# Macaron block on one core: the second attention runs on over chunk boundaries, x is split once, the first stage decodes two units per chunk

### What is the reference?

```
x += 0.5 * ffn0(layernorm(x))      # packed 4-bit weights, 256 -> 2048 -> 256, gelu
x += attn0(layernorm(x))           # 16 heads, causal
x += 0.5 * ffn0(layernorm(x))
x += 0.5 * ffn1(layernorm(x))      # 32 routed experts of 176, 2 shared
x += attn1(layernorm(x))           # the second attention
x += 0.5 * ffn1(layernorm(x))

def attn1(x):                      # x [8, 256, 256], 16 heads of 128
    q = rmsnorm(x @ wq.T + bq, gq); k = rmsnorm(x @ wk.T + bk, gk)   # norms over all 2048 channels
    v = x @ wv.T + bv
    # scores: q and its rolls by 1, 2, 4, 8 channels, mixed with w_mix, against
    # the keys at 16 shifts (0, +-1, +-2, +-4 ... +128), then softmax
    return out @ wo.T + bo
```

### What does the change do?

In the attention block the loop over chunks is written out, prologue and epilogue are left only at the two ends, and heads count on into the next chunk. x is split once, into `xn_high` and `xn_low` of all tokens. The Gram matmuls go two chunks ahead, the products one. In the first stage each chunk decodes two units, and the folded matrices have two buffers, stored later.

```diff
@@ dequantise_and_normalise, SyncE
-                    if u >= 5:
-                        store_folded(u - 5)
+                    if u == 6:
+                        store_folded(0)
...
-                store_folded(NCH - 1)
-                sp.wait_ge(m_stored, 16 * NCH)
+                for g in range(1, NCH):
+                    store_folded(g)
@@ ScalarE
+                take_square(0)
                 for c in range(NCH):
-                    take_square(c)
                     take_root(c)
-                    store(c)
+                    if c + 1 < NCH:
+                        signs(2 * c + 2)
                     if c >= 1:
                         take_high(c - 1)
-                    signs(c + 2)
+                    take_head(4 * c)
+                    store(2 * c)
+                    take_head(4 * c + 1)
+                    if c + 1 < NCH:
+                        signs(2 * c + 3)
+                        take_square(c + 1)
+                    take_head(4 * c + 2)
                     if c >= 1:
                         split_high(c - 1)
-                    for h in range(4 * c, 4 * c + 4):
-                        take_head(h)
-                store(NCH)
-                signs(NCH + 2)
+                    take_head(4 * c + 3)
+                    if c + 1 < NCH:
+                        store(2 * c + 1)
...
@@ VectorE
                     make_diag(c)
-                    take_bits(c + 2)
+                    if c + 1 < NCH:
+                        take_bits(2 * c + 2)
...
-                    take_values(c + 1)
+                    take_values(2 * c + 1)
...
+                        take_bits(2 * c + 3)
                     if c >= 1:
                         split_low(c - 1)
-                take_bits(NCH + 2)
+                    if c + 1 < NCH:
+                        take_values(2 * c + 2)
                 low_part(NCH - 1)
-                take_values(NCH + 1)
-                take_bits(NCH + 3)
-                take_values(NCH + 2)
-                take_values(NCH + 3)
@@ near_attention, Gram block, TensorE
                     forms(0)
+                    forms(1)
                     for c in range(NCH):
                         norms(c)
-                        if c + 1 < NCH:
-                            forms(c + 1)
+                        if c + 2 < NCH:
+                            forms(c + 2)
                         spread_norms(c)
@@ VectorE (GpSimd splits two chunks ahead in the same way)
+                    products(0)
+                    for c in range(NCH):
+                        if c + 1 < NCH:
+                            products(c + 1)
+                        invert_roots(c)
@@ attention block
+            prologue()
+            for c in range(NCH):
+                chunk_of_steps(c)
+            epilogue()
+
+        def later(c, m, b, by):
+            h = 4 * m + b + by
+            if isinstance(h, int) and h >= HEADS:
+                return None if isinstance(c, int) and c == NCH - 1 else (c + 1, h - HEADS)
+            return c, h
@@ GpSimd (ScalarE's xc_high goes likewise)
-                with pool.Fori(0, NCH) as c:
-                    take_low(c)
-                    program(pool, c, lambda c: None, step, lambda c: out_weights_low(c, HEADS - 1))
+                program(pool, lambda: None, step, lambda: out_weights_low(NCH - 1, HEADS - 1))
@@ TensorE
                 def step(c, m, b):
+                    nxt, new = later(c, m, b, 1), later(c, m, b, 2)
+                    if nxt:
+                        scores(*nxt, (b + 1) % 2)
+                    if new:
+                        keys(*new)
+                        values(*new, b % 2)
+                    turn_probs(c, 4 * m + b, b % 2)
+                    if new:
+                        queries(*new)
+                    if last_one(c, m, b):
+                        project_out(*last_one(c, m, b))
+                    context(c, 4 * m + b, b, bool(new))
@@ VectorE, in step
+                    if isinstance(h, int) and h == 1 and not (isinstance(c, int) and c == 0):
+                        add_chunk(c - 1)         # x += y + bias, before in the epilogue
```

More of the change, by code:

```diff
@@ L179, in _ @@
                                      ).then_inc(scale_in[b], 16)
-                store_folded(NCH - 1)
-                sp.wait_ge(m_stored, 16 * NCH)
+                for g in range(1, NCH):
+                    store_folded(g)
+                for b in range(2):
+                    sp.wait_ge(m_stored[b], 16 * (NCH // 2))
             @block.tensor
@@ L430, in _ @@
                 make_circ()
-                for h in range(8):
+                for h in range(4):
                     make_circ_g(h)
@@ L440, in _ @@
                         centre(c + 1)
-                    take_values(c + 1)
-                    if c < 2:
-                        for h in range(4 * c + 8, 4 * c + 12):
+                    take_values(2 * c + 1)
+                    if c + 1 < NCH:
+                        for h in range(4 * c + 4, 4 * c + 8):
                             make_circ_g(h)
+                        take_bits(2 * c + 3)
                     if c >= 1:
                         split_low(c - 1)
-                take_bits(NCH + 2)
+                    if c + 1 < NCH:
+                        take_values(2 * c + 2)
                 low_part(NCH - 1)
-                take_values(NCH + 1)
-                take_bits(NCH + 3)
-                take_values(NCH + 2)
-                take_values(NCH + 3)
                 split_low(NCH - 1)
@@ L2102, in near_attention @@
         two = lambda name, shape, dt=F32: [one(f"{name}{i}", shape, dt) for i in range(2)]
-        xc_high, xc_low = one("xc_high", [P, KT, CH], F32R), one("xc_low", [P, KT, CH], F32R)
+        x_high, x_low = (lambda c: k.xn_high[:, :, chunk(c)]), (lambda c: k.xn_low[:, :, chunk(c)])
         mask, vec, b_out = one("mask", [P, 2, SEQ]), one("vec", [P, 5, HEADS]), one("b_out", [P, KT])
@@ L2149, in forms @@
                                     hi, lo = form_high[:, side, w], form_low[:, side, w]
-                                    nc.tensor.matmul(out, hi, x_high[c % 2][:, kt], start=kt == 0, stop=False)
-                                    nc.tensor.matmul(out, hi, x_low[c % 2][:, kt], start=False, stop=False)
-                                    last = nc.tensor.matmul(out, lo, x_high[c % 2][:, kt], start=False, stop=kt == o)
+                                    nc.tensor.matmul(out, hi, x_high(c)[:, kt], start=kt == 0, stop=False)
+                                    nc.tensor.matmul(out, hi, x_low(c)[:, kt], start=False, stop=False)
+                                    last = nc.tensor.matmul(out, lo, x_high(c)[:, kt], start=False, stop=kt == o)
                             last.then_inc(form_done, 1)
@@ L2186, in take_high @@
                     def take_high(c):
[L2187 to L2191, removed]
+                        nc.scalar.activation(x_high(c), k.xn[:, :, chunk(c)], ACT.Copy).then_inc(xc_high_done, 1)
                     for c in range(NCH):
-                        if c + 1 < NCH:
-                            take_high(c + 1)
+                        take_high(c)
+                    for c in range(NCH):
                         if c:
@@ L2228, in _, with products @@
                                             ).then_inc(bias_step, 1)
-                    for c in range(NCH):
+                    def products(c):
                         for side in range(2):
@@ L2232, in _ @@
                             if c:
-                                dve.wait_ge(prods_added, 2 * c)
+                                dve.wait_ge(prods_added, 2 * (c - 1) + side + 1)
                             for o in range(KT):
@@ L2253, in take_low @@
                         pool.wait_ge(xc_high_done, c + 1)
-                        nc.gpsimd.tensor_tensor(x_low[c % 2][:], k.xn[:, :, chunk(c)], x_high[c % 2][:].bitcast(F32),
+                        nc.gpsimd.tensor_tensor(x_low(c), k.xn[:, :, chunk(c)], x_high(c).bitcast(F32),
                                                 ALU.subtract).then_inc(xc_ready, 1)
                     take_low(0)
+                    take_low(1)
                     for c in range(NCH):
-                        if c + 1 < NCH:
-                            take_low(c + 1)
+                        if c + 2 < NCH:
+                            take_low(c + 2)
                         if c:
@@ L2290, in near_attention, with program, chunk_of_steps, last_one @@
         y_added, scale_ready = name("y_added"), name("scale_ready")
[L2291 to L2298, removed]
-                for b in range(4):
[L2300 to L2306, removed]
+        QUADS = HEADS // 4
+        def program(eng, prologue, step, epilogue):
+            def chunk_of_steps(c):
+                for b in range(4):
+                    step(c, 0, b)
+                with eng.Fori(1, QUADS - 1) as m:
+                    for b in range(4):
```

(156 more changed lines are left out.)

90 lines of the change are left out of this document (23 added, 67 removed).

### Where does the old version spend its time?

One profiled execution on the slowest core, in us unless ns is written; L12 is line 12 of the kernel. 1 busy time (PEld: TensorE's weight loads), 2 busy tenths in 40 slices (PEclk: granted clock), 3 DMA queues, 4 the chain that ended last, 5 costly groups with the idle time before them and its releaser, 6 DMA issues. The chain is left out here.

```text
span 3023.6 us, 47803 instructions
## 1 busy us (share of the span) xinstructions
PE 2719.0 (90%) x13794; PEld 2233.5 (74%) x13794; DVE 1781.2 (59%) x2690; ACT 1422.3 (47%) x2946; POOL 758.4 (25%) x650
## 2 busy tenths in 40 slices
PE   6399988888989799988999987989999897899998
PEld 5388866777877588855787765978889795677776
DVE  4445546777868444555555544767767675645554
ACT  2244435666767444432333332656656564333333
POOL 1140002222222320000444323222222222033433
PEclk7699988999999899988999987999999998999999
DMA  5445531100101145525777731323223230577777
GB/s 168 172 135 194 192 118 30 34 29 28 36 28 36 49 158 195 191 89 151 241 246 240 244 122 44 98 75 95 84 90 95 86 98 25 144 233 242 240 242 225
DMA packets 226957, 396.34 MB, mean 131 GB/s; under 512 B 24968, under 2 KB 54152, under 8 KB 225928
## 3 DMA queue, kind: packets, MB, share of 16 engines
q1 hardware_dynamic: 223048, 386.55, 40.8%
q10 hardware_dynamic: 3840, 8.92, 0.8%
HBM read 327.31 MB, written 68.07 MB: 131 GB/s over the span
## 5 line engine op out<-in xcount | busy, mean ns | idle before, releaser
L900 POOL TENSOR_TENSOR acted_f<-acted_f,w_all_f 128x512 f32<-128x512 f32 x222 | 288.3, 1299 | 602.7 <-ACT acted_f L977 588.4
L2365 POOL TENSOR_TENSOR probs_a<-probs_a,inverse_a 128x512 f32<-128x512 f32 x128 | 130.7, 1042 | 460.0 <-DVE inverse_a L2611 460.0
L769 DVE TENSOR_TENSOR prod_f<-acted_f,banks 128x512 f32<-128x512 f32 x128 | 88.0, 687 | 237.2 <-ACT acted_f L734 237.1
L1016 DVE TENSOR_TENSOR h_tail_f<-prod_f,h_tail_f 48x512 fp32r<-48x512 f32 x111 | 142.1, 1280 | 86.2 <-ACT h_tail_f L985 86.2
L983 ACT ACTIVATE h_high_f<-prod_f 128x512 fp32r<-128x512 f32 x111 | 70.3, 633 | 240.7 <-DVE prod_f L1006 235.0
L921 PE MATMUL banks<-xn_low_f,gu_f 128*128 128x512 f32 (+1 forms) x444 | 175.1, 394 | 0.0
L920 PE MATMUL banks<-xn_high_f,gu_f 128*128 128x512 f32 (+1 forms) x444 | 175.0, 394 | 0.0
L922 PE MATMUL banks<-xn_high_f,gu_f 128*128 128x512 f32 (+1 forms) x444 | 173.7, 391 | 0.0
L1008 DVE TENSOR_TENSOR prod_f<-acted_f,banks 48x512 f32<-48x512 f32 x111 | 76.8, 692 | 156.7 <-POOL acted_f L900 156.5
L1574 POOL TENSOR_TENSOR wi_low_a<-w_in_a,wi_high_a 128x256 fp32r<-128x256 f32 x66 | 56.9, 863 | 395.0 <-ACT wi_high_a L1815 395.0
L977 ACT ACTIVATE acted_f<-bank 128x512 f32<-128x512 f32 x111 | 66.5, 599 | 187.1 <-PE bank L922 187.1
(11 more groups left out here) (413 smaller groups left out, 8829.9 us busy)
## 6 DMA issues: line engine op xcount, KB each, us to landing
gu_f<-expert_split SPq DMA_DIRECT2D x333, 256.0 KB, 3.1
dn_f<-expert_split SPq DMA_DIRECT2D x222, 256.0 KB, 3.6
expert_split<-ex_split_f SPq DMA_DIRECT2D x104, 512.0 KB, 3.0
w_all_f<-combine_rows SPq DMA_DIRECT2D x111, 256.0 KB, 3.9
ex_raw_f<-in_split_raw SPq DMA_DIRECT2D x104, 256.0 KB, 3.4
wk_a<-expert_split SPq DMA_DIRECT2D x64, 256.0 KB, 2.7
wv_a<-expert_split SPq DMA_DIRECT2D x32, 512.0 KB, 3.7
wq_a<-expert_split SPq DMA_DIRECT2D x64, 256.0 KB, 2.7
```

The source lines that it names most:

```text
L900: nc.gpsimd.tensor_tensor(acted[i][z].unsqueeze(1), acted[i][z].unsqueeze(1), w_all[z, bass.ds(n & 1, 1)], ALU.mult).then_inc(weighted[i], 1)
L1016: nc.vector.tensor_tensor(h_tail[GT], prod[1][UT], h_tail[UT].bitcast(F32), ALU.subtract).then_inc(h_split[1], 1)
L2365: last = nc.gpsimd.tensor_tensor(probs[b][:, :, i], probs[b][:, :, i], inverse[b][:, i].unsqueeze(2).to_broadcast([P, 2, SEQ]), ALU.mult)
```

### How fast was the old version?

| what | value |
|---|---|
| median of 3 runs | 3020.11 us |
| the profiled execution's own time | 3025.43 us |
| its span | 3023.6 us |
| mean granted TensorE clock | 0.941 |
| TensorE busy | 2719.0 us (90%) |
| VectorE busy | 1781.2 us (59%) |
| ScalarE busy | 1422.3 us (47%) |
| GpSimd busy | 758.4 us (25%) |

### What happened to the run time?

New time over old: 0.9726, so faster.

The changed kernel takes 2940.85 us (median of 4 runs, 2933.47 to 2948.64) against 3025.26 us (median of 4, 3012.93 to 3031.98) for the kernel before: a ratio of 0.9726, 95% interval 0.9682 to 0.9769. The profiled execution took 2940.84 us, its span is 2938.1 us.

A forecast was written before the change was run, and what follows sets the result against it. The prediction took the stages as serial, so all gains lie on the path, with TensorE saturated inside attention chunks. Gains 50 + 3 + 6 + 14 = 73 us; 3020 - 73 = 2947 us, range 2927 to 2972.

The forecast's parts named there:

- Boundaries: Second attention: each of three chunk boundaries loses about 18 us to drain, second split and refill; 50 of 54 us gained.
- What the handoff costs instead: Second attention's boundaries: residual addition on VectorE, about 1.5 us beside an engine 15.79 of 20 us busy; 50 of 54 kept.
- First chunk's own split: Second attention's first chunk: saves its split of x, 2.37 us on GpSimd, 3 us with ScalarE's part.
- Gram block: Gram stage, steps of 9.7 us: products a chunk ahead fill VectorE's waits; 6 us gained over three to four steps.
- First stage: First stage: two units per chunk remove most of the head-weights wait and decoding tail, some 20 us; 14 taken, earlier chunks stretch.

### Why was the prediction right, and where it missed?

The main cause of the measured gain is the second attention: its stretch fell from 657.7 to 608.8 us, 48.9 of the 85.5 us between the two profiled spans. Of these, 36.8 us are the drain and refill at three chunk boundaries (with only the boundaries closed again the stretch took 645.6 us and the whole kernel 2978.72 us against 2940.85), and 12.1 us are the second split of x, which the kernel before repeated in each chunk (the loop over chunks, the only other difference, cost nothing: written out alone it left the stretch at 658.4 us). The next part in size is the first stage with 22.7 us, where the prediction had the smaller size and only part of the reason.

- **Boundaries, foretold 50 us: right, 48.9.** The prediction compared the rate of matmuls inside a chunk (133 in 20 us) with the period at which the split of x recurred (167 us for 149 us of work). This counts idle time and slow-clock time together. A reading of the waits alone would have found less: around the first boundary TensorE was idle for 10.5 us more than at the handoff that replaces it, and another 6.3 us were lost while it was busy, up to 5 of them by the granted clock of 0.90 in that window of 50 us. It named the split as part of the boundary but gave it no size of its own. TensorE's wait for it was 0.8 us at the first boundary; taking it away was worth 4 per boundary. Key matmuls started 0.42 us apart with it (granted clock 0.50, which is 1.2 GHz) and 0.23 without (1.00, 2.4 GHz). At one boundary of another kernel with the repeated split the clock stayed at 1.00, and there the split cost 1.6 us, with a wait of 1.30, against 3.6 us at half clock. The Trainium skill, in "TensorE: Matmul & The Clock Gate", section "Wait — 56ns, not 53.3ns?", has 426.7 ns from start to start for 512 columns at the lower clock and 215.7 at the higher; the trace agrees with the first, and shows some 15 ns more for the second (0.23 us, the figure that holds here), in a stream that loads weights for every matmul.
- **What the handoff costs instead, foretold as 1.5 us of VectorE work and 4 us in all: about right.** The residual addition takes 1.40 us on VectorE, and TensorE is idle 0.82 us at each of the three handoffs, waiting for the low part of the transposed probabilities that VectorE makes behind the addition.
- **First chunk's own split, foretold 3 us: 1.4.** From the last spread norm to the first key scaling it takes 7.7 us instead of 9.1. Without the split the next wait stood in its place: before, the first key matmul waited for the split; now it waits for the first key weights, whose load is issued at 1826.47 us and whose first matmul starts at 1829.12.
- **Gram block, foretold 6 us: 5.2.** With the order of before put back and x still split once it took 45.3 us again, against 39.8.
- **First stage, foretold 14 us: 22.7.** This is the term that was mis-sized, and its reasons were half right. The prediction held two things for the cause: a wait for the fourth group of head weights, and three units of codes left after the loop. It put both to the decoding of two units per chunk, and took 6 us off for chunks that this stretches. The wait for the weights was there (10.8 us), but loading them earlier alone left the stage's end at 139.8 us: ScalarE waited at the same time for the single buffer of the folded matrices to be stored (8.82 us before, 4.83 with the weights earlier), and TensorE then for ScalarE. With the weights earlier and a second buffer the stage ended at 123.1 us, 16.2 of the 22.7 us, while still decoding one unit per chunk. In the changed kernel it is the second unit per chunk that brings the weights early (their load went out at 67.74 us instead of 100.33), as foretold; the 6.5 us that are left are the shorter tail and the other changes of order, less what the second unit stretches (the last chunk's reciprocal came 2.6 us later), and these weren't told apart. The second buffer stood in the diff, and the prediction gave it no price: without it the early weights left the end where it was.
- **Not foretold: 7.3 us in unchanged code.** 5.3 of them lie between the first matmul of the first feed-forward and the first attention. Over eight profiled kernels this stretch took 326.1 to 329.5 us in the four with the changed first stage and 329.2 to 331.6 in the other four, and the first attention behind it, the same code in all, 501.1 to 512.9 us. All the unchanged code together took 2165.2 to 2172.9 us in the first four and 2163.4 to 2172.5 in the others, so the 7.3 us are no more than executions differ. The kernel before had its profile taken in an execution of 3025.43 us, where the median of nine others is 3019.77. With the first stage changed alone the kernel gained 20 us in all and the stage 22.1. That none of the 7.3 us follows from the change isn't shown.

The sum of 73 us fell 11 short of the 84 between the medians: 9 of the first stage, 7 of unchanged code, less the 3.5 that the other terms had too much; a microsecond lies between spans and medians. That 2947 came within 6 us of 2940.85 is in part luck: the forecast started from 3020.11 us, 5 below the median of before that the result has, and this made up for part of the 11.

### What carries over to other kernels?

Price a drained pipeline by the work it doesn't do (matmuls in the boundary's window against the steady rate), not by the waits that the trace lists: here idle time was two thirds of the loss, and the lower clock most of the rest. When a wait is the longest of its stretch, ask which engine would stand next if it were gone: here a load and a store held the same chunk through two engines, and removing the load's wait changed only the name of the wait. A buffer doubled in passing in a diff deserves a price of its own.

### What did the runs show of the hardware?

A wait of 0.8 us stood where 4 us could be won: the clock was at 0.50 around it, which cost 2.0 us over the boundary's last output matmuls and the first keys and values. The clock had fallen before the wait, in a stretch in which TensorE was busy for 3.1 to 3.8 of each 5 us. With x split once the same stretch has 3.0 to 3.8 of each 5 us, and there the clock stayed at 1.00; the busy share doesn't tell the two apart. In the kernels that split x in each chunk the granted clock fell at two places of a boundary, among the last output matmuls (0.50 in 2030 to 2035 us) and some 17 us later, at 14 of their 15 profiled boundaries; at one it fell at the second place alone. With the boundaries closed but x split once only the second fall was left, at the three boundaries alike, and with the handoffs of the changed kernel neither. Writing the loop over chunks out in all engines made no difference that the trace shows: 658.4 us against 657.7.
